# Two-part load of the first row tile, first block made by VectorE, and layer norm's work at another place, in a graph-polynomial kernel

**Profile.** How to read it: one execution, slowest core, us unless ns; L and a number is a source line. 1 busy time by engine, 2 the same in 40 slices (tenths; PEclk the granted TensorE clock), 3 DMA queues, 4 the chain that set the end, 5 groups by cost and what they waited for, 6 DMA issues and landing times.

```text
span 238.4 us, 3414 instructions
## 1 busy us (share of the span) xinstructions
PE 233.1 (98%) x1194; PEld 198.0 (83%) x1194; DVE 190.2 (80%) x319; ACT 90.7 (38%) x192; POOL 68.0 (29%) x75
## 2 busy tenths in 40 slices
PE   6999999999999999999999999999999999999995
PEld 6888888878898889889889888988988988886794
DVE  1597979999925979978879979969987997939585
ACT  3796795395518026043426226224222622020000
POOL 3000005610023700000000681465167055452642
PEclk9999999999999999999999999999999999999999
DMA  5988804653992833999547302101000000000010
GB/s 186 423 323 302 185 22 131 163 100 110 344 340 79 240 123 95 298 259 270 108 138 190 59 22 78 15 22 33 0 22 16 7 10 19 14 11 11 21 66 20
DMA packets 23703, 29.06 MB, mean 122 GB/s; under 512 B 14635, under 2 KB 19042, under 8 KB 23690
## 3 DMA queue, kind: packets, MB, share of 16 engines
q1 hardware_dynamic: 22170, 27.11, 38.7%
q0 software_dynamic: 1520, 1.79, 3.0%
HBM read 28.18 MB, written 0.71 MB: 121 GB/s over the span
## 4 chain that ended last, share of the span: by engine, by line
PE 93%; DVE 2%; DMA 2%; ACT 1%; issue 1%; SPq 0%; DVEq 0%; ACTq 0%
PE U L1031 28%; PE U L1032 28%; PE U L1033 28%; PE U L1027 3%; PE U L1026 3%; DMA row_stage<-in_adj_dram 2%; PE T L1005 1%; DVE A_lo L674 1%; PE U L1105 1%; ACT A_hi L488 1%; ACT prod L568 1%; PE U L1013 1%; PE U L1018 1%; PE U L1014 1%; DVE y_out L885 0%
## 5 line engine op out<-in xcount | busy, mean ns | idle before, releaser
L1031 PE MATMUL U<-A_hi,L_lo 128*128 128x512 f32 (+5 forms) x331 | 119.9, 363 | 0.2 <-ACT prod L568 0.2
L1032 PE MATMUL U<-A_lo,L_hi 128*128 128x512 f32 (+5 forms) x331 | 119.6, 362 | 0.0
L1033 PE MATMUL U<-A_hi,L_hi 128*128 128x512 f32 (+5 forms) x331 | 119.6, 362 | 0.0
L1031 PEld LDWEIGHTS U<-A_hi,L_lo 128*128 128x128 f32 (+1 forms) x331 | 60.7, 183 | 10.7 <-ACT prod L568 0.4
L1032 PEld LDWEIGHTS U<-A_lo,L_hi 128*128 128x128 f32 (+1 forms) x331 | 60.6, 183 | 10.1
L1033 PEld LDWEIGHTS U<-A_hi,L_hi 128*128 128x128 f32 (+1 forms) x331 | 60.5, 183 | 10.2
L461 POOL DMA_INDIRECT scrap<-g_scratch,scrap x24 | 26.4, 1102 | 87.5 <-DVE scrap L906 78.6
L506 ACT ACTIVATE LT<-LT,s 128x128 f32<-128x128 f32 x80 | 24.3, 389 | 35.8 <-DVE LT L723 35.8
L461 POOL DMA_INDIRECT h<-g_scratch,scrap x20 | 23.5, 1175 | 14.5 <-DVE scrap L906 9.6
L568 ACT ACTIVATE prod<-U 128x1354 f32<-128x1354 f32 (+1 forms) x10 | 13.0, 1298 | 36.2 <-PE U L1027 29.0
L827 DVE CUSTOM_DVE_ANT_0 prod<-prod,vec_bc 128x1354 f32<-128x1354 f32 (+1 forms) x15 | 23.3, 1554 | 2.2 <-DMA prod<-in_adj_dram 1.6
(11 more groups left out here) (153 smaller groups left out, 186.8 us busy)
## 6 DMA issues: line engine op xcount, KB each, us to landing
prod<-in_adj_dram SPq DMA_DIRECT2D x19, 677.0 KB, 5.5
row_stage<-in_adj_dram SPq DMA_DIRECT2D x32, 160.0 KB, 4.7
vec_bc<-vec_scratch SPq DMA_DIRECT2D x3, 677.0 KB, 3.9
row_stage<-in_adj_dram SPq DMA_DIRECT2D x2, 677.0 KB, 5.1
V<-in_adj_dram SPq DMA_DIRECT2D x2, 677.0 KB
prod<-in_adj_dram SPq DMA_DIRECT2D x2, 338.5 KB
row_stage<-in_adj_dram SPq DMA_DIRECT2D x32, 16.0 KB
scrap<-g_scratch,scrap POOLq DMA_INDIRECT x24, 2.4
```

Of the source, the lines that this page charges most:

```text
L1031: mm.matmul(o, lo, A_hi[:, k, c0:c1], start=(k == 0), stop=False)
L1032: mm.matmul(o, hi, A_lo[:, k, c0:c1], start=False, stop=False)
L1033: return mm.matmul(o, hi, A_hi[:, k, c0:c1], start=False, stop=False)
```

**Old kernel.**

| what | us |
|---|---|
| median of three runs | 240.2 (240.11 to 240.53) |
| time of the profiled execution | 240.17 |
| its span in the trace | 238.4 |
| TensorE busy | 233.1 (98%) |
| VectorE busy | 190.2 (80%) |
| ScalarE busy | 90.7 (38%) |
| GpSimd busy | 68.0 (29%) |

**Computes.**

```python
def laplacian(A):
    dinv = 1.0 / sqrt(sum(A, axis=-1))
    return A * dinv[:, None] * dinv[None, :]

h = maximum(layernorm(x), 0.0)
S = laplacian(adj)
t = sigmoid(theta)
S = I + t[0] * S + t[1] * (S @ S)
S = laplacian(S)
S = S * (rank within each row < 4)
out = x + (S @ h) @ W.T + b
```

**Patch.**

- Row tile 0 is loaded in two transfers, columns 0 to 805 and the rest, and ScalarE copies and sums it in two parts.
- VectorE makes both the high part and the full value of the diagonal block of row tile 0 directly from PSUM (scale and diagonal in one operation), and the high part of the diagonal block of row tile 1. ScalarE makes the other high parts directly from PSUM as well.
- The scale is formed as the reciprocal of deg x (1 + exp(-theta)).
- TensorE runs the passes of the head's row blocks in the order high x high, low x high, high x low for both tiles, transposes row tile 1 between passes of the first block, and runs the last two row blocks tile by tile.
- The mean of the layer norm comes after the packed blocks, its GpSimd work beside the transpose of row tile 2, its square root after the first scaling of that tile, and the ReLU moves to the PSUM copy of h.

```diff
+    SPLIT = 806
-            load_head(0)
-            load_head(1)
+            load_head(0, 0, SPLIT, first_cols_in)
+            load_head(0, SPLIT, N, stage_in[0])
+            load_head(1, 0, N, stage_in[1])
...
-            nc.gpsimd.tensor_scalar(xc, xc, 0.0, None, ALU.max).then_inc(ln_step, 1)
+            pool.wait_ge(ln_rstd, 1)
+            nc.gpsimd.tensor_tensor(h[:, :, :], xc, rstd_bc, ALU.mult).then_inc(h_ready, 1)
             pool.wait_ge(small_in, 48)
             nc.gpsimd.tensor_tensor(y_out[:, :, :], y_out[:, :, :],
                                     b_bc[:, :].unsqueeze(1).to_broadcast([P, NT, F]), ALU.add).then_inc(xb_ready, 1)
-            pool.wait_ge(ln_step, 2)
-            pool.wait_ge(ln_rstd, 1)
-            nc.gpsimd.tensor_tensor(h[:, :, :], xc, rstd_bc, ALU.mult).then_inc(h_ready, 1)
...
+            def first_row_sum():
+                act.wait_ge(first_cols_in, 16)
+                nc.scalar.activation(A_hi[:, 0, 0:SPLIT], row_stage[:, 0, 0:SPLIT], ACT.Copy,
+                                     accum_out=deg_begun[:, :]).then_inc(sum_begun, 1)
+                act.wait_ge(stage_in[0], stage_count(0))
+                nc.scalar.activation(A_hi[:, 0, SPLIT:N], row_stage[:, 0, SPLIT:N], ACT.Copy,
+                                     accum_out=deg[:, 0:1]).then_inc(deg_ready, 1)
...
-            def head_scale(k, m0, m1):
+            def head_block(k, m0, high_to):
 
                 kr = lanes(k)
-                nc.scalar.activation(head_LT[0:kr, k % 4, m0:m1, :], T[0:kr, m0:m1, (k % 4) * P:(k % 4 + 1) * P],
+                turned = T[0:kr, :, (k % 4) * P:(k % 4 + 1) * P]
+                if k == 1:
+                    act.wait_ge(own_scaled, 1)
+                nc.scalar.activation(L_hi[0:kr, m0:high_to, k * P:(k + 1) * P], turned[:, m0:high_to, :],
+                                     ACT.Copy, scale=s[0:kr, k:k + 1]).then_inc(hd_Lhi, 1)
+                if k == 1:
+                    act.wait_ge(own_high, 2)
+                nc.scalar.activation(head_LT[0:kr, k % 4, m0:HEAD, :], turned[:, m0:HEAD, :],
                                      ACT.Copy, scale=s[0:kr, k:k + 1]).then_inc(hd_scaled, 1)
...
             act.wait_ge(LT_turned, 1)
             scale_main(LT2, BLK[0]).then_inc(LT2_scaled, 1)
+            act.wait_ge(ln_sqrt_in, 1)
+            nc.scalar.activation(rstd[:, :], mean[:, :], ACT.Sqrt).then_inc(ln_sqrt, 1)
...
+            def own_block_high(k):
+
+                dve.wait_ge(T_made, k + 1)
+                dve.wait_ge(s_ready, k + 1)
+                if k == 1:
+                    dve.wait_ge(hd_scaled, 1)
+                v.scalar_tensor_tensor(L_hi[:, k, k * P:(k + 1) * P], T[:, k, k * P:(k + 1) * P], s[:, k:k + 1],
+                                       t0_ident[:, :], ALU.mult, ALU.add).then_inc(own_high, 1)
+
+            def first_block():
+
+                own_block_high(0)
+                v.scalar_tensor_tensor(head_LT[:, 0, 0, :], T[:, 0, 0:P], s[:, 0:1], t0_ident[:, :],
+                                       ALU.mult, ALU.add).then_inc(own_scaled, 1)
+                dve.wait_ge(own_high, 1)
+                dve.wait_ge(own_scaled, 1)
+                v.tensor_tensor(L_lo[:, 0, 0:P], head_LT[:, 0, 0, :], L_hi[:, 0, 0:P].bitcast(f32),
+                                ALU.subtract).then_inc(hd_Llo, 1)
...
             for k in range(2, NB):
                 if k == 8:
...
-                    dve.wait_ge(x_in, 32)
-                    v.reduce_sum(mean[:, :], y_out[:, :, :], AX.X).then_inc(ln_sum, 1)
-                    dve.wait_ge(ln_sum, 1)
-                    v.tensor_scalar(mean[:, :], mean[:, :], 1.0 / F, None, ALU.mult).then_inc(ln_mean, 1)
...
+            dve.wait_ge(x_in, 32)
+            v.reduce_sum(mean[:, :], y_out[:, :, :], AX.X).then_inc(ln_sum, 1)
+            dve.wait_ge(ln_sum, 1)
+            v.tensor_scalar(mean[:, :], mean[:, :], 1.0 / F, None, ALU.mult).then_inc(ln_mean, 1)
+            turn_tile(2, 0, LT2)
             dve.wait_ge(ln_centered, 1)
             v.reduce_sum(mean[:, :], h[:, :, :], AX.X).then_inc(ln_var, 1)
             dve.wait_ge(ln_var, 1)
             v.tensor_scalar(mean[:, :], mean[:, :], 1.0 / F, EPS, ALU.mult, ALU.add).then_inc(ln_sqrt_in, 1)
-            turn_tile(2, 0, LT2)
-            dve.wait_ge(ln_sqrt, 1)
-            rsqrt_newton(rstd[:, :], mean[:, :], ln_newton, 0)
-            dve.sem_inc(ln_rstd, 1)
-            turn_mix(2, 0)
...
+            dve.wait_ge(ln_sqrt, 1)
+            rsqrt_newton(rstd[:, :], mean[:, :], ln_newton, 0)
+            dve.sem_inc(ln_rstd, 1)
+            low_L2(0)
             times_vector(0, yv, 0, 1)
-            low_L2(0)
+            turn_mix(2, 0)
...
             pe.wait_ge(ident_ready, 1)
-            keep_busy(8)
-            for m, busy in enumerate((4, 3)):
-                pe.wait_ge(stage_in[m], stage_count(m))
-                transpose_piece(m, BLK[0], m).then_inc(T_made, 1)
-                keep_busy(busy)
+            keep_busy(9)
+            pe.wait_ge(first_cols_in, 16)
+            pe.wait_ge(stage_in[0], stage_count(0))
+            transpose_piece(0, BLK[0], 0).then_inc(T_made, 1)
+            keep_busy(3)
...
             def first_block():
 
-                hi, lo = L_hi[:, 0, 0:P], L_lo[:, 0, 0:P]
                 pe.wait_ge(deg_ready, 1)
+                pe.wait_ge(own_high, 1)
+                one_pass(0, L_hi, A_hi, start=True)
+                pe.wait_ge(stage_in[1], stage_count(1))
+                transpose_piece(1, BLK[0], 1).then_inc(T_made, 1)
+                pe.wait_ge(hd_Llo, 1)
+                one_pass(0, L_lo, A_hi)
                 pe.wait_ge(hd_Lhi, 1)
-                for c0, c1 in CH:
-                    mm.matmul(U[0][:, c0:c1], hi, A_hi[:, 0, c0:c1], start=True, stop=False)
+                one_pass(1, L_hi, A_hi, start=True)
                 pe.wait_ge(lo_ready, 1)
...
+                one_pass(0, L_hi, A_lo)
+                pe.wait_ge(hd_Llo, 2)
+                one_pass(1, L_lo, A_hi)
+                one_pass(1, L_hi, A_lo)
...
+            for k in range(2, NT - 2):
+                head_step(k)
+            pe.wait_ge(lo_ready, lo_count(NT - 1))
+            pe.wait_ge(hd_Llo, NB + 1)
+            for m in range(HEAD):
+                for k in (NT - 2, NT - 1):
+                    for c0, c1 in CH:
+                        ins = three_passes(m, k, c0, c1, P)
+                ins.then_inc(U_done, 1)
```

More of the change, by code:

```diff
@@ L108, in poly_graph_kernel @@
         t = sb("t", [P, 2])
+        t_inv = sb("t_inv", [P, 2])
+        deg_begun = sb("deg_begun", [P, 1])
         deg = sb("deg", [P, NB])
-        rdeg = sb("rdeg", [P, NB])
+        s_inv = sb("s_inv", [P, NB])
         s = sb("s", [P, NB])
@@ L171, in poly_graph_kernel @@
         cleared, stage_cleared = sem("cleared"), sem("stage_cleared")
+        first_cols_in, sum_begun, deg_whole = sem("first_cols_in"), sem("sum_begun"), sem("deg_whole")
         th_exp, t_part, t_ready, t0i_ready = sem("th_exp"), sem("t_part"), sem("t_ready"), sem("t0i_ready")
@@ L178, in poly_graph_kernel @@
         xb_ready = sem("xb_ready")
-        deg_ready, rdeg_ready, s_ready = sem("deg_ready"), sem("rdeg_ready"), sem("s_ready")
+        deg_ready, s_inv_ready, s_ready = sem("deg_ready"), sem("s_inv_ready"), sem("s_ready")
         lo_ready, sign_mended, main_scaled = sem("lo_ready"), sem("sign_mended"), sem("main_scaled")
-        T_made, T_used = sem("T_made"), sem("T_used")
+        T_made = sem("T_made")
+        own_high, own_scaled = sem("own_high"), sem("own_scaled")
         hd_scaled, hd_diag, hd_Lhi, hd_Llo = sem("hd_scaled"), sem("hd_diag"), sem("hd_Lhi"), sem("hd_Llo")
@@ L275, in _, with load_head @@
         def _(sp):
-            def load_head(m):
-                sp.dma_start(row_stage[:, m, 0:N], full_tiles(adj)[:, m, :]).then_inc(stage_in[m], 16)
+            def load_head(m, c0, c1, signal):
+                sp.dma_start(row_stage[:, m, c0:c1], full_tiles(adj)[:, m, c0:c1]).then_inc(signal, 16)
             def load_stage(m, signal):
@@ L489, in row_sum @@
                                      accum_out=deg[0:lanes(k), k:k + 1]).then_inc(deg_ready, 1)
-            def head_scale(k, m0, m1):
+            def head_block(k, m0, high_to):
                 kr = lanes(k)
-                nc.scalar.activation(head_LT[0:kr, k % 4, m0:m1, :], T[0:kr, m0:m1, (k % 4) * P:(k % 4 + 1) * P],
-                                     ACT.Copy, scale=s[0:kr, k:k + 1]).then_inc(hd_scaled, 1)
[L497 to L501, removed]
+                turned = T[0:kr, :, (k % 4) * P:(k % 4 + 1) * P]
[6 more added lines that the diff above has]
+                nc.scalar.activation(head_LT[0:kr, k % 4, m0:HEAD, :], turned[:, m0:HEAD, :],
+                                     ACT.Copy, scale=s[0:kr, k:k + 1]).then_inc(hd_scaled, 1)
             def scale_main(main, blocks=range(MIX)):
@@ L510, in _ @@
             nc.scalar.activation(t[:, :], th[:, :], ACT.Exp, scale=-1.0).then_inc(th_exp, 1)
```

(114 more changed lines are left out.)

**After the run.** The edit hardly moved the run time (-0.37%).

The changed kernel takes 239.26 us (median of six runs, 239.18 to 239.54) against 240.19 us before: 0.93 us less, a ratio of 0.9963 with a 95% interval of 0.9952 to 0.9974. The profiled execution is the slowest of the six, 239.54 us with a span of 237.8 us.

The account below looks back on a forecast made before the run. TensorE was taken to set the time, so a shorter start should arrive undiminished at the end. Block 2 about 0.8 us earlier plus another 0.2 us gave 1.0 to 1.1 us: 239.1 us, range 238.6 to 239.7.

Parts of the forecast that it names:

- Fewer hand-overs between the scale and the first matmul: Start of the kernel: one VectorE operation replaces three hand-overs that took 1.27 us from scale's end to first matmul; 0.8 us less.
- The row tile in two transfers: Start: first 806 columns of row tile 0 arrive about 0.69 us earlier, so ScalarE's copy ends some 0.4 us earlier.
- The transposes of row tile 1 among the matmuls: Head: four transposes, done in idle time before, now stand among TensorE's matmuls; about 0.6 us lost.
- The wait for the low half of A: Head: TensorE's 0.2 us wait goes, as passes that do not need the low half run first.
- the wait for the copy of the first product: End of the head: TensorE's 0.2 us wait goes, as the copy is hidden.
- Running the last two row blocks tile by tile: End of the head: this order hides the copy of the first product; another 0.2 us gained.
- The layer norm's move changes no wait of TensorE that I can see: Layer norm: moving it leaves TensorE's waits as they were and frees VectorE while the packed blocks are made.
- a late low part of row tile 2: Row tile 2: if GpSimd's two passes run long under the transpose, TensorE waits about 1.6 us, making it 240.8 us.

**Why the prediction was right, and where one step of it was not.**

The prediction was 239.1 us with a range of 238.6 to 239.7; measured was 239.26 us against 240.19. The main cause is the earlier start of TensorE, which works almost without a gap from there to the end. Its first matmul starts 0.82 us earlier in the profile of the changed kernel, and 1.10 us earlier in two other kernels with the same start. Chiefly it comes from the first diagonal block, which VectorE now makes in one operation from PSUM: with that block alone sent through ScalarE, VectorE and ScalarE again, the kernel took 240.18 us, and all of the 0.93 us was gone. The terms of the sum, one by one:

- Fewer hand-overs between the scale and the first matmul were put at 0.8 us. With them put back, the first matmul came 0.73 us later behind the first copy, and the time rose by 0.92 us. Right in mechanism and size.
- The row tile in two transfers was put at 0.4 us. With one transfer the kernel took 239.86 us, 0.60 us more. The mechanism is right. The size is not well known: the first matmul came at 8.29 us with one transfer and at 7.66 to 8.15 us in four kernels with two, as the landing of the first part varied from 4.88 to 5.37 us between executions.
- The transposes of row tile 1 among the matmuls were put at 0.6 us lost; the chain of waits has 0.47 us.
- The wait for the low half of A, 0.2 us, and the wait for the copy of the first product, 0.2 us, were to go, and both are gone from TensorE's waits. Each had cost more than that figure. The matmul behind the first wait started 1.05 us after the first matmul before the change; the transposes that now follow the same three matmuls start after 0.70 us. The matmul behind the second wait started 0.47 us after its predecessor, where 0.15 us is usual.
- Running the last two row blocks tile by tile was to hide the copy of the first product. With these blocks in their old order TensorE waits 0.16 us for the copy again and the kernel took 239.47 us, 0.21 us more, which the spread of the runs does not separate. But the new order does not hide the copy by itself, as the next point shows.
- "The layer norm's move changes no wait of TensorE that I can see": this step failed, and it failed twice in opposite ways. With the layer norm put back and the new head kept, TensorE waits 0.41 us at row tile 2 for the copy of the first product, because ScalarE comes to that copy 1.85 us later (49.09 instead of 47.24 us). But the move also leaves GpSimd's program two records shorter in the trace (125 instead of 127). The kernel then ends 2.41 us after its last store was issued instead of 2.04 us, and the difference lies between GpSimd's last two semaphore events, 0.45 us apart instead of 0.08. Two idle memsets on GpSimd gave it back: 238.87 us. The two effects, about 0.4 us won and 0.4 us lost, cancel, so the kernel with the layer norm as before took 239.35 us and looked as if the move did nothing.

That the total came out right is partly luck. From the first matmul to row tile 2 TensorE took 42.35 us before and takes 41.98 us now. That is 0.37 us won, where the terms, 0.6 us against twice 0.2, gave 0.2 us lost. Behind it 0.14 us is lost up to the last store and 0.37 us after it, and the prediction had neither. The two errors nearly cancel.

The terms undone one at a time, 0.92, 0.60 and 0.21 us, add up to more than the gain. The transposes' 0.47 us and the 0.37 us at the end stand against them, and the wait for the copy comes back when either the tile order or the layer norm is put back, so single terms do not add. Two parts of the change were not undone alone. One is the new order of the passes. The other is the new form of the scale, which by the traces gained nothing: from the end of ScalarE's copy to the end of the scale it was 0.62 us before and is 0.64 us now.

The way to a slower end that the prediction named, a late low part of row tile 2, exists in small: two VectorE operations beside GpSimd took 1.91 and 3.07 us instead of 0.68 and 1.55 us, and a matmul started 0.1 us late. The prediction had 1.6 us for it.

**What to carry to other kernels.**

Where one engine works without gaps from its first instruction to the end, count the hand-overs in front of that first instruction: three small operations on two engines cost 0.73 us more than one on one engine. A change that seems to do nothing can be two effects that cancel, and the trace separates them: compare the issue of the last store, then the time from there to the end. When the latter moves by a fixed amount between kernels, as by the 0.37 us here, try two idle instructions more on an engine before looking for a reason in the computation. The price of a wait is read from the start of one matmul to the start of the next: two waits listed with 0.2 us each held up the next matmul by 0.35 and 0.32 us.

**What was not expected of the hardware.**

Two GpSimd instructions more or less moved the end by 0.37 us: four kernels with 125 GpSimd records end 2.41 to 2.43 us after their last store, three with 127 end after 2.04 us. Two kernels that differ only in two idle memsets on GpSimd stand on either side. Why the last semaphore event comes late at 125 stays open.

A VectorE operation with two SBUF inputs was held up by GpSimd for nearly the whole duration of GpSimd's: 1.91 us against 0.68 us alone, beside a GpSimd operation of 1.37 us (0.68 + 1.37 = 2.05). The transpose of row tile 2, which has one input, ran beside two GpSimd operations of 1.37 and 1.36 us and took 2.61 us; the other transposes of this size take 2.58 us on average. The Trainium skill, "SBUF — State Buffer", section "SBUF: two separate sides", calls the port pair that VectorE and GpSimd share an exclusive lock, held for a whole instruction, which a VectorE operation with two SBUF inputs needs against a GpSimd operation that reads SBUF; this case's trace agrees, with these numbers.
